# Relative-position attention on one Trainium2 core: the keys' position scores turned into the score banks ahead of the score products

## The chip, the cores and the metric

The kernel runs on one NeuronCore of a Trainium2 chip. The metric is the device time in microseconds (us) of one execution, lower is better. TensorE (PE, with PEld for its weight loads), VectorE (DVE), ScalarE (ACT), GpSimd (POOL) and the DMA queue of SyncE (SP) run beside each other and meet at semaphores.

## The reference, cut to what matters

One perceiver layer: a cross attention, a relative-position self attention and a soft mixture of experts, each added to x. The change lies in the self attention. B = 16 sequences of S = 64 tokens, D = 512, H = 16 heads of 32:

```python
scores = jnp.einsum('bhsd,bhkd->bhsk', q, k) / jnp.sqrt(hd * 3)
c2p = jnp.einsum('bhsd,hkd->bhsk', q, pos_k)          # then gathered along the relative position
scores = scores + c2p / bias_scale
p2c = jnp.einsum('bhsd,hkd->bhsk', k, pos_q)          # gathered too, with keys and queries swapped
scores = scores + p2c.swapaxes(-1, -2) / bias_scale
probs = softmax(scores)
ctx = jnp.einsum('bhsk,bhkd->bhsd', probs, v)
```

So each score is the sum of three terms: a product of a query and a key, the query's position score c2p, and the key's position score p2c, which is computed with the keys as rows and has to be transposed.

## The kernel before, in words

The 1024 tokens lie in T = 8 tiles of 128 tokens, two sequences each. The kernel goes through phases, each a block that all engines enter and leave together: queries, context, projections (`phase_projections`), attention (`phase_attention`, from L1103), norms, routing, experts. Each PSUM bank holds 128 x 512 f32. In the attention, four banks (`s_banks`) hold scores, one for each head of a group of four, two (`p_banks`) take transposes, two (`o_banks`) the attended values.

Position scores c2p and p2c were written to DRAM by the phase before and come back shifted by the row: SP loads c2p of a tile (L187) and p2c of a tile (two loads, L193), three tiles ahead in three buffers (`NREL` = 3). Tiles 0 to 2 are issued in the phase before; the load of tile t from 3 on waits until the scores of tile t-3 are read (`sc_ready`). All three loads of a tile count on one semaphore, `rel_loaded`.

For tile t:

- TensorE, `scores(t)`: 64 matmuls of 32 rows by 64 columns (L1163), 16 to a bank; the first of each bank and half of the partitions starts the bank (`start=(g == 0)`). Then 8 transposes of p2c, 128x128 each, two to a bank, are accumulated on top (L1168), and the second of each bank reports the bank (`sc_done`). It waits for `sc_ready` of the whole tile before (the banks are free) ahead of the products, and for `rel_loaded` ahead of the transposes.
- VectorE adds c2p while it reads each bank into `sc` (L1230, four times, each counts one on `sc_ready`), and takes the maximum after each two (L1238, `hsmax`).
- GpSimd subtracts the maximum (L1148), ScalarE takes the exponential (L1277, `pr`).
- TensorE, `turn_probs(t)`: 8 transposes of `pr` into `p_banks` (L1182), which ScalarE copies to `prT` (L1264).
- TensorE, `attend(t)`: 64 matmuls of 64x64 by 64x33 with V (L1196) into `o_banks`, reported once (`pv_done`). The 33rd column is the sum of the probabilities.
- VectorE takes the reciprocals (L1248, `hsrec`) and multiplies (L1251, `hatt`, `att_ready`).
- TensorE, `turn_attended(t)`: 4 transposes of `hatt` into `p_banks[0]` (L1208), which ScalarE copies to `AT` (L1269). It waits for `att_ready` of its tile, for the first half of the next tile's `prT` (same bank) and for the `AT` before.

The order of each engine is written out by hand, as a loop over turns. TensorE in turn t does `turn_probs(t-2)`, `scores(t)`, `turn_attended(t-3)`, `attend(t-2)`. VectorE in turn t does the four adds and two maxima of tile t, and only then, in order, the reciprocals and the multiplication of tile t-2. So the `hatt` that `turn_attended(t-3)` of turn t needs is the last thing that VectorE does in turn t-1. ScalarE in turn t does `prT` of tile t-2, `AT` of tile t-3, `pr` of tile t-1.

Of the kernel before, what the change touches and what calls it, by code (L numbers as in the profile page):

```python
# [14 lines left out]
P = 128  # L15
B = 16
S = 64
# [3 lines left out]
T = TOK // P  # L21
# [4 lines left out]
G = H // 4  # L26
# [1076 lines left out]
def phase_attention(nc, a, sem, retire, sb, over, bank, ident, QTn, KTh, V2, c2p, p2c, AT,  # L1103
# [11 lines left out]
    s_banks, p_banks, o_banks = bank[0:4], bank[4:6], bank[6:8]  # L1115

    sc_done = sem("hsc_done")
# [11 lines left out]
    NR = 3  # L1129
    NREL = len(c2p)  # L1130

    with nc.Block() as block:
        @block.sync
        def _(sp):

            sp.dma_start(Wo[:, :, :], a["hWo"].rearrange("(c p) n -> p c n", p=P)).then_inc(wo_loaded, 16)
            for t in range(NREL, T):
                sp.wait_ge(sc_ready, 4 * (t - NREL + 1))
                load_c2p(sp, t)
                load_p2c(sp, t)  # L1140
# [11 lines left out]

        @block.tensor
        def _(pe):
            def scores(t):
                if t:
                    pe.wait_ge(sc_ready, 4 * t)
                for g in range(G):
                    x, y = g // 2, g % 2
                    for b in range(2):  # L1160
                        for h in range(4):
                            rows = slice(32 * h, 32 * h + 32)
                            pe.matmul(s_banks[h][64 * b:64 * b + 64, (2 * y + x) * S:(2 * y + x + 1) * S],  # L1163
                                      QTn[rows, g, (2 * t + b) * S:(2 * t + b + 1) * S],
                                      KTh[rows, g, :, 2 * t + b, :], start=(g == 0), stop=False, skip_group_check=True)
                pe.wait_ge(rel_loaded[t % NREL], 16 * NR * (t // NREL + 1))
                for q in range(8):
                    last = pe.matmul(s_banks[q // 2][:, (q % 2) * P:(q % 2 + 1) * P], p2c[t % NREL][:, :, :, q],  # L1168
                                     ident[:, :], start=False, stop=(q % 2 == 1), is_transpose=True,
                                     skip_group_check=True)  # L1170
                    if q % 2:
                        last.then_inc(sc_done, 1)

            def turn_probs(t):
                for k in range(2):
                    pe.wait_ge(pr_ready, 2 * t + k + 1)
                    if t:
                        pe.wait_ge(prT_ready, 2 * (t - 1) + k + 1)
                    if k == 0 and t >= 2:
                        pe.wait_ge(AT_ready, t - 1)  # L1180
                    for q in range(4 * k, 4 * k + 4):
                        last = pe.transpose(p_banks[k][:, (q % 4) * P:(q % 4 + 1) * P], pr[t % 2][:, q, :, :],  # L1182
                                            ident[:, :])
                    last.then_inc(pr_turned, 1)

            def attend(t):
                if t:
                    pe.wait_ge(att_ready, 2 * t)
                for q in range(8):
                    if q % 4 == 0:  # L1190
                        pe.wait_ge(prT_ready, 2 * t + q // 4 + 1)
                    s = 4 * (q % 2) + q // 2
                    for b in range(2):
                        for x in range(2):
                            rows = slice(64 * x, 64 * x + 64)
                            last = pe.matmul(o_banks[x][64 * b:64 * b + 64, s * (HD + 1):(s + 1) * (HD + 1)],  # L1196
                                             prT[t % 2][rows, q, 64 * b:64 * b + 64],
                                             V2[rows, t, b, s, :], start=True, stop=True)
                last.then_inc(pv_done, 1)

            def turn_attended(t):

                pe.wait_ge(att_ready, 2 * (t + 1))
                pe.wait_ge(prT_ready, 2 * min(t + 1, T - 1) + 1)
                if t:
                    pe.wait_ge(AT_ready, t)
                for c in range(NC):
                    last = pe.transpose(p_banks[0][:, c * P:(c + 1) * P],  # L1208
                                        att[t % 2][:, c // 2, 4 * (c % 2):4 * (c % 2) + 4, :], ident[:, :])
                last.then_inc(att_turned, 1)  # L1210

            for t in range(T + 3):
                if 2 <= t < T + 2:
                    turn_probs(t - 2)
                if t < T:
                    scores(t)
                if t >= 3:
                    turn_attended(t - 3)
                if 2 <= t < T + 2:
                    attend(t - 2)  # L1220

# [648 lines left out]
```

## Time and profile before

| what | us |
|---|---|
| median of 3 runs | 523.03 |
| lowest and highest of them | 520.24, 527.88 |
| the profiled execution | 524.61 |
| its span in the profile | 522.8 |
| attention's first and last TensorE group start in it | 293.97, 342.47 |

Read it like this: all rows come from the profiled execution, whose time is 1.8 us over its span. Starts are counted from the beginning of the span. The end that the profile gives for a matmul is modelled, so the distance between the starts of two groups is the firmer number. A row of a timeline merges neighbouring instructions of one line and engine.

### The profile page before, as it was taken

The page shows a single profiled execution, that of the slowest core. Times are in us where ns is not written, and L with a number is a line of the kernel's source. Part 1 is how long each engine was busy: PE and PEld are TensorE (multiplying, and loading weights), DVE is VectorE, ACT ScalarE, POOL GpSimd, SP SyncE. Part 2 cuts the span into 40 slices and gives each one's busy share as a digit, 9 for nine tenths or more (in the row PEclk, how much of TensorE's full clock was granted, in tenths as well). Part 3 has the DMA queues.
Part 4 walks back from the last instruction along what each step waited for, and adds up shares of the span by engine and source line. Part 5 has one row for each costly group of instructions (what it writes and reads, how often), then busy time and mean ns, then how long its engine had stood idle before and what let it go on. Part 6 is the DMA issues. An engine that isn't in the chain of part 4 may idle for free. (4 is left out here: it accounts for less than half of the span.)

```text
span 522.8 us, 9294 instructions
## 1 busy us (share of the span) xinstructions
PE 464.9 (89%) x3720; PEld 323.6 (62%) x3720; DVE 265.2 (51%) x560; ACT 179.6 (34%) x364; POOL 169.0 (32%) x148
## 2 busy tenths in 40 slices
PE   6999988999977999889999688869795888999997
PEld 2476854433325887778888577748574666864444
DVE  3847133323328754241246687749775783015555
ACT  0423133322244424231320134643243575234332
POOL 0006143224003437043000143355563441007773
PEclk9999999999997999989869899979899799999999
DMA  8991061799854000094285375055001303300111
GB/s 269 303 396 58 1 267 55 322 372 426 334 192 144 1 1 0 1 317 168 57 308 121 116 216 156 4 178 226 0 1 32 132 0 99 144 0 21 42 40 61
DMA packets 23227, 72.97 MB, mean 140 GB/s; under 512 B 2320, under 2 KB 3856, under 8 KB 19728
## 3 DMA queue, kind: packets, MB, share of 16 engines
q1 hardware_dynamic: 23184, 72.38, 39.3%
q8 instruction: 29, 0.48, 0.4%
q14 instruction: 14, 0.11, 0.1%
HBM read 60.84 MB, written 11.53 MB: 138 GB/s over the span
## 5 line engine op out<-in xcount | busy, mean ns | idle before, releaser
L1715 POOL TENSOR_TENSOR so_lo<-so,so_hi 128x512 fp32r<-128x512 f32 x28 | 35.2, 1292 | 45.8 <-ACT so_hi L1793 45.8
L1148 POOL TENSOR_TENSOR sc<-sc,hsmax 128x512 f32<-128x512 f32 x16 | 16.7, 1044 | 79.7 <-DVE hsmax L1238 79.7
L1806 DVE TENSOR_TENSOR so<-bank,M 128x512 f32<-128x512 f32 x32 | 22.1, 692 | 38.7 <-PE bank L1750 35.4
L1793 ACT ACTIVATE so_hi<-so 128x512 fp32r<-128x512 f32 x32 | 20.2, 633 | 30.1 <-DVE so L1806 25.5
L645 PE MATMUL bank<-ctx,probT 128*64 128x512 f32 x128 | 29.2, 598 | 0.0
L1738 PE MATMUL bank<-SI,WR 128*128 128x256 f32 x128 | 27.9, 380 | 1.4 <-PEq L1551 1.4
L595 POOL TENSOR_SCALAR mask_bias<-mask 128x512 f32<-128x512 uint8 x8 | 11.9, 1490 | 52.8 <-DVE sm L687 38.2
L1738 PEld LDWEIGHTS bank<-SI,WR 128*128 128x128 f32 x128 | 24.2, 190 | 5.0 <-issue 1.8
L844 POOL TENSOR_TENSOR xA_lo<-AT,xA_hi 128x512 fp32r<-128x512 f32 x8 | 10.7, 1334 | 42.5 <-ACT xA_hi L1064 42.5
L1393 PE MATMUL bank<-MU,XNT 128*128 128x256 f32 x64 | 16.9, 411 | 5.9 <-ACT XNT L1444 3.5
L1230 DVE TENSOR_TENSOR sc<-bank,c2p 128x256 f32<-128x256 f32 x32 | 17.4, 584 | 8.3 <-PE bank L1168 8.3
L1049 DVE COPY qp<-bank 128x288 f32<-128x288 f32 x32 | 13.2, 453 | 16.3 <-PE bank L949 16.0
L687 DVE TENSOR_TENSOR sm<-bank,mask_bias 128x512 f32<-128x512 f32 x8 | 5.5, 692 | 31.1 <-PE bank L626 31.1
L626 PE MATMUL bank<-ctxT,QT 128*64 128x512 f32 x80 | 19.0, 600 | 2.3 <-ACT ctxT L717 1.6
L325 PE MATMUL bank<-WR 128*128 128x512 f32 x32 | 16.6, 680 | 4.7 <-DMA WR<-in_xWk 4.7
L1571 POOL TENSOR_SCALAR c_bd<-ce,crec 64x256 f32<-64x256 f32 x16 | 14.8, 923 | 15.5 <-DVE crec L1655 11.1
L1057 DVE TENSOR_TENSOR V<-bank,hbv 64x256 f32<-64x256 f32 x32 | 13.5, 422 | 11.6 <-PE bank L53 10.9
L315 POOL TENSOR_TENSOR xWfc_lo<-WR,xWfc_hi 128x512 fp32r<-128x512 f32 x4 | 5.5, 1408 | 41.8 <-PE bank L333 41.8
L1610 PE MATMUL bank<-dT,XN 64*128 64x256 f32 x128 | 17.7, 420 | 1.3 <-DVE SI L1665 1.3
L645 PEld LDWEIGHTS bank<-ctx,probT 128*64 128x64 f32 x128 | 8.6, 136 | 15.5 <-issue 15.5
L1393 PEld LDWEIGHTS bank<-MU,XNT 128*128 128x128 f32 x64 | 12.3, 202 | 8.7 <-ACT XNT L1444 4.7
L680 DVE COPY ctxT<-bank 128x512 f32<-128x512 f32 x12 | 8.2, 689 | 16.4 <-PE bank L610 16.3
(243 smaller groups left out, 1115.2 us busy)
## 6 DMA issues: line engine op xcount, KB each, us to landing
ctx<-in_ctx SPq DMA_DIRECT2D x16, 1024.0 KB, 9.5
ctxTw<-in_ctxT SPq DMA_DIRECT2D x6, 1024.0 KB, 9.9
scr_c2p<-qp SPq DMA_DIRECT2D x8, 576.0 KB, 6.6
scr_p2c<-qp SPq DMA_DIRECT2D x8, 576.0 KB, 5.8
ctxT<-in_ctxT SPq DMA_DIRECT2D x4, 1024.0 KB, 10.5
c2p<-scr_c2p SPq DMA_DIRECT2D x8, 512.0 KB, 4.1
p2c<-scr_p2c SPq DMA_DIRECT2D x16, 256.0 KB, 5.2
WR<-in_w SPq DMA_DIRECT2D x1, 4096.0 KB, 15.2
```

The source lines that it names most:

```text
L325: last = pe.matmul(m1_banks[i][:, :], Wq[:, c, i * P:(i + 1) * P], Wk[:, c, :], start=(c == 0), stop=(c == NC - 1))
L626: last = pe.matmul(s_banks[t % 2][64 * b:64 * b + 64, :], QT[:, c, t * P + 64 * b:t * P + 64 * b + 64], ctxT[t][:, b, c, :], start=(c == 0 ...
L645: last = pe.matmul(o_bank[64 * b:64 * b + 64, :], probT[t % 2][:, k, 64 * b:64 * b + 64], ctx[t % 3][:, b, k, :], start=(k == 0), stop=(k ...
L1148: pool.tensor_tensor(pairs, pairs, smax[t % 2][:, 8 * k:8 * k + 8].unsqueeze(2).broadcast_to([P, 8, S]), ALU.subtract).then_inc(shifted, 1)
L1230: dve.tensor_tensor(sc[t % 2][:, 2 * h:2 * h + 2, :, :], s_banks[h][:, 0:4 * S].rearrange("p (y x j) -> p y x j", y=2, x=2), c2p[t % NREL] ...
L1393: last = pe.matmul(bank[6][:, 0:ES], XNT[t % 2][:, c, :], MU[:, c, :], start=(c == 0), stop=(c == NC - 1))
L1571: pool.tensor_scalar(c_bd[t % 2][q, :, :, b, :].rearrange("p g e s -> p (g e) s"), ce[t % 2][q, :, :, :].rearrange("p g e s -> p (g e) s") ...
L1610: last = pe.matmul(si_banks[k][:, (c % 2) * ES:(c % 2 + 1) * ES], XN[q, t, c * P:(c + 1) * P], dT[t % 2][q, :], start=True, stop=True)
L1715: eng.tensor_tensor(so_lo[n % NSO][:, :], so[n % NSO][:, :], so_hi[n % NSO][:, :].bitcast(F32), ALU.subtract).then_inc(ready, 1)
L1738: last = pe.matmul(bank[e % 4][:, 0:B * SL], W1[:, e, c, :], SI[:, c, e, :, :], start=(c == 0), stop=(c == NC - 1))
L1793: act.activation(so_hi[n % NSO][:, :], so[n % NSO][:, :], ACT.Copy).then_inc(so_hi_ready, 1)
L1806: dve.tensor_tensor(so[n % NSO][:, :], bank[g][:, :], b2x[:, g, :], ALU.add).then_inc(so_ready, 1)
```

## The change

`scores` is split in two. The new `shifts(t)` holds both waits and the 8 transposes of p2c, which now start the banks (`start=(q % 2 == 0)`) and leave them open. `scores(t)` holds the 64 products alone, which are added on top, and the last products of each bank report it (`sc_done`). In a turn, TensorE does `turn_probs(t-2)`, `shifts(t)`, `turn_attended(t-3)`, `scores(t)`, `attend(t-2)`: the three kinds of 128x128 transposes stand together, and `turn_attended` with its waits is ahead of the score products. Nothing changes on the other engines.

```diff
-            def scores(t):
+            def shifts(t):
+
                 if t:
                     pe.wait_ge(sc_ready, 4 * t)
+                pe.wait_ge(rel_loaded[t % NREL], 16 * NR * (t // NREL + 1))
+                for q in range(8):
+                    pe.matmul(s_banks[q // 2][:, (q % 2) * P:(q % 2 + 1) * P], p2c[t % NREL][:, :, :, q],
+                              ident[:, :], start=(q % 2 == 0), stop=False, is_transpose=True, skip_group_check=True)
+
+            def scores(t):
                 for g in range(G):
                     x, y = g // 2, g % 2
                     for b in range(2):
                         for h in range(4):
                             rows = slice(32 * h, 32 * h + 32)
-                            pe.matmul(s_banks[h][64 * b:64 * b + 64, (2 * y + x) * S:(2 * y + x + 1) * S],
-                                      QTn[rows, g, (2 * t + b) * S:(2 * t + b + 1) * S],
-                                      KTh[rows, g, :, 2 * t + b, :], start=(g == 0), stop=False, skip_group_check=True)
-                pe.wait_ge(rel_loaded[t % NREL], 16 * NR * (t // NREL + 1))
-                for q in range(8):
-                    last = pe.matmul(s_banks[q // 2][:, (q % 2) * P:(q % 2 + 1) * P], p2c[t % NREL][:, :, :, q],
-                                     ident[:, :], start=False, stop=(q % 2 == 1), is_transpose=True,
-                                     skip_group_check=True)
-                    if q % 2:
-                        last.then_inc(sc_done, 1)
+                            last = pe.matmul(s_banks[h][64 * b:64 * b + 64, (2 * y + x) * S:(2 * y + x + 1) * S],
+                                             QTn[rows, g, (2 * t + b) * S:(2 * t + b + 1) * S],
+                                             KTh[rows, g, :, 2 * t + b, :], start=False, stop=(g == G - 1),
+                                             skip_group_check=True)
+                            if g == G - 1 and b:
+                                last.then_inc(sc_done, 1)
@@
                 if 2 <= t < T + 2:
                     turn_probs(t - 2)
                 if t < T:
-                    scores(t)
+                    shifts(t)
                 if t >= 3:
                     turn_attended(t - 3)
+                if t < T:
+                    scores(t)
                 if 2 <= t < T + 2:
                     attend(t - 2)
```

## Rows read from the trace of the kernel before

**Rows 1.** The page, part 1: busy time of each engine.
```profile
PE 464.9 (89%) x3720; PEld 323.6 (62%) x3720; DVE 265.2 (51%) x560; ACT 179.6 (34%) x364; POOL 169.0 (32%) x148
```

**Rows 2.** Waits, 290 to 345 us: who waited for whom, total, times, longest.
```profile
DVE sc L1230 <- PE bank L1168: 8.3, 8, 1.7
...
PE bank L1196 <- issue: 3.1, 3, 1.7
...
PE bank L1163 <- issue: 0.8, 2, 0.6
```

**Rows 3.** Timeline, 323 to 332 us: start, us, engine, line, op, idle before.
```profile
323.14 1.10 DVE L1230 TENSOR_TENSOR sc<-bank,c2p 128x256 f32<-128x256 f32 x2
...
324.26 1.09 PE L1182 MATMUL bank<-ident,pr 128*128 128x128 f32 x8
...
325.28 0.78 PEld L1163 LDWEIGHTS bank<-KTh,QTn 32*64 32x64 f32 x64 [0.17 <-issue]
325.29 0.91 PE L1163 MATMUL bank<-KTh,QTn 32*64 32x64 f32 x64
...
326.13 1.16 PE L1168 MATMUL bank<-ident,p2c 128*128 128x128 f32 x8
326.65 1.08 DVE L1230 TENSOR_TENSOR sc<-bank,c2p 128x256 f32<-128x256 f32 x2 [0.78 <-PE bank L1168]
...
327.12 0.60 PE L1208 MATMUL bank<-ident,hatt 128*128 128x128 f32 x4
...
327.65 1.14 PE L1196 MATMUL bank<-V,prT 64*64 64x33 f32 x64
...
328.38 1.09 DVE L1230 TENSOR_TENSOR sc<-bank,c2p 128x256 f32<-128x256 f32 x2
...
328.93 0.94 PEld L1182 LDWEIGHTS bank<-ident,pr 128*128 128x128 f32 x8 [0.25 <-ACT pr L1277]
...
330.34 0.75 DVE L1251 TENSOR_TENSOR hatt<-bank,hsrec 128x256 f32<-128x256 f32 x2
...
331.84 1.08 DVE L1230 TENSOR_TENSOR sc<-bank,c2p 128x256 f32<-128x256 f32 x2 [0.74 <-PE bank L1168]
```

**Rows 4.** Timeline, 335 to 339 us, a turn without scores.
```profile
335.53 0.76 DVE L1251 TENSOR_TENSOR hatt<-bank,hsrec 128x256 f32<-128x256 f32 x2
...
336.34 0.66 PE L1208 MATMUL bank<-ident,hatt 128*128 128x128 f32 x4 [1.05 <-DVE hatt L1251]
...
336.93 1.14 PE L1196 MATMUL bank<-V,prT 64*64 64x33 f32 x64
...
338.13 0.28 DVE L1248 RECIPROCAL hsrec<-bank 128x8 f32<-128x8 f32 x2 [1.84 <-PE bank L1196]
```

**Rows 5.** Timeline, 293 to 305 us, the first three tiles.
```profile
293.97 0.90 PE L1163 MATMUL bank<-KTh,QTn 32*64 32x64 f32 x64 [2.14 <-PEq L814]
...
295.33 1.06 DVE L1230 TENSOR_TENSOR sc<-bank,c2p 128x256 f32<-128x256 f32 x2 [1.68 <-PE bank L1168]
...
298.14 1.28 PE L1163 MATMUL bank<-KTh,QTn 32*64 32x64 f32 x64 [1.89 <-DVE sc L1230]
...
299.35 1.97 PE L1168 MATMUL bank<-ident,p2c 128*128 128x128 f32 x8
...
300.08 1.08 DVE L1230 TENSOR_TENSOR sc<-bank,c2p 128x256 f32<-128x256 f32 x2 [1.27 <-PE bank L1168]
...
302.94 0.91 PE L1163 MATMUL bank<-KTh,QTn 32*64 32x64 f32 x64 [0.18 <-DVE sc L1230]
...
304.31 1.09 DVE L1230 TENSOR_TENSOR sc<-bank,c2p 128x256 f32<-128x256 f32 x2 [0.70 <-PE bank L1168]
```

**Rows 6.** Windows: stretch, us, busy time by engine, PEclk, DMA share, GB/s.
```profile
298.10:302.90 4.80, 4.62 (x80) 4.27 (x80) 3.46 (x6) 1.95 (x4) 2.12 (x3) 0.56 0.79 228
```

**Rows 7.** The tile p2c: its loads, and their time to landing.
```profile
L193 SPq DMA_DIRECT2D p2c<-scr_p2c x16: 579/607/617, 274.3 to 319.6; - x16
...
DMA to landing us min/median/max: 3.8/5.2/6.0
```

## The prediction

> **What bounds the kernel now.** I read the page first, for the engines' shares, then the waits of the attention, then its timeline, one turn at a time. TensorE is busy for 89% of the span [rows 1], but that is an average over seven phases. The change touches one, some 49 us long, and there the question is which cycle of waits sets the length of a turn. In the wait list the telling entry is a small one: VectorE waits for the p2c transposes 8 times, once per tile, 8.3 us in all [rows 2].
>
> One undisturbed turn [rows 3]: TensorE starts `turn_probs` at 324.26, the products at 325.29, the p2c transposes at 326.13, `turn_attended` at 327.12, `attend` at 327.65, and could start the next `turn_probs` at about 328.68, where the weight loads wait 0.25 us for ScalarE's `pr`. That is 1.03 + 0.84 + 0.99 + 0.53 + 1.28 = 4.67 us. VectorE starts the adds at 326.65 and the next tile's at 331.84, 5.19 us later, of which it waits 0.74. So TensorE (with ScalarE's 0.25) is the bound by a little, and VectorE has under a microsecond to spare. That spare time is what I follow.
>
> **The change part by part.** No instruction is added or removed: 64 products, 8 + 8 + 4 transposes, 64 products with V per tile stay, and so do all waits. What changes is what stands between two waits.
>
> *The distance from free banks to full banks.* Both kernels may touch the banks only when all four adds of the tile before are done. Before, two groups follow until VectorE can start: in tile 2, products at 302.94, VectorE at 304.31, 1.37 us [rows 5]. (It needs only the first bank's two transposes.) After, the order is p2c transposes, then `turn_attended`, then products, and the first bank is full only with the last products. Transposes up to the next kind: 1.10 us (1.03 for `turn_probs`, whose busy time is 1.09 against 1.16, rows 3). Products until VectorE starts: 0.91 busy and some 0.03 for the signal; the same relation is 1.14 busy and 1.20 to the waiting reciprocal for `attend` [rows 4]. I take 0.94. So without `turn_attended` it is 1.10 + 0.94 = 2.04 us in place of 1.37, that is 0.67 more.
>
> *The wait that moves.* `turn_attended(t-3)` needs `hatt` of its tile, which VectorE makes last in its turn: after the fourth add come the second maximum, the reciprocals and `hatt`. From the end of the fourth add, 328.38 + 1.09 = 329.47, to the end of `hatt`, 330.34 + 0.75 = 331.09, are 1.62 us [rows 3]. Before, TensorE reached `turn_attended` about 1.8 us behind the point where the banks were free (0.84 + 0.99), and usually started later than that, so `hatt` was always there; it never cost anything while there were scores to do. After, TensorE arrives there with only the p2c transposes in between, 0.99 us behind the free banks, and has to wait 0.6 to 0.7 us. Behind the waiting instruction stand the 64 products, and VectorE waits for these. So a loop closes that runs through VectorE's whole turn:
>
> - adds of a tile, first start to fourth end: 329.47 - 326.65 = 2.82 [rows 3]
> - from there to `hatt` done: 1.62 [rows 3]
> - signal to TensorE: 335.53 + 0.76 = 336.29 to 336.34, 0.05 [rows 4]
> - `turn_attended` to the start of the next group: 336.93 - 336.34 = 0.59 [rows 4]
> - products until VectorE's first add: 0.94
>
> The sum is 6.02 us per turn. It holds for the turns with both parts, t = 3 to 7. From the first add of tile 2 (304.31) to that of tile 7 (331.84) the kernel took 27.53 us before [rows 5, 3]; five turns of 6.02 are 30.1. That is +2.6 us. The average before was 5.5, not 5.19, since some turns hold pauses that the profile can't explain: three inside `attend`, 3.1 us in all, the longest 1.7, and two ahead of or inside the products, 0.8 in all [rows 2]. In the new order TensorE stands idle for 6.02 - 4.56 = 1.46 us per turn, and `attend` lies ahead of that idle time, so I count such a pause as swallowed. If none were, they would add 3.1 + 0.8 = 3.9: bounds 0 and +3.9, and I take 0 as `attend` is off the new loop.
>
> *The first three tiles.* No `turn_attended` yet, so each costs the longer distance alone. Tile 2: +0.67. Tile 1 runs at a mean granted clock of 0.56 [rows 6], near the lower of TensorE's two levels (1.2 GHz), after TensorE had been idle between tile 0 and tile 1; the products take 1.28 us and the p2c transposes 1.97 there [rows 5]. So transposes and then products take about 1.90 + 1.33 = 3.2 us against 300.08 - 298.14 = 1.94: +1.3. Tile 0 is at 1.36 before [rows 5]; 2.04, with a little of the products at the low clock, makes +0.8. Bounds for the three together: 2.0 if the clock is up (3 x 0.67), 3.6 if tile 2 is slow as well. I take 2.8, as the idle time ahead of tile 1 stays.
>
> *The chain after the last scores.* From the first add of tile 7 to `turn_attended(5)` is 336.34 - 331.84 = 4.50 us in both, the way through VectorE; nothing is gained or lost behind it.
>
> *The wait for p2c, now ahead of the products.* The last load is issued at 319.6 and lands within 6.0 us, by 325.6 [rows 7]; its tile's turn begins near 330. The load of a tile is released by the adds three tiles back, so in both orders it has two turns and more. Cost nothing, hidden by those turns; without this cover it would be under a microsecond per tile, since the products stood ahead of it for 0.84 [rows 3].
>
> *What TensorE gains.* `turn_probs` to `shifts` needs no change of shape. Ahead of the products the weight loads stood idle 0.17 us, cause "issue" [rows 3]. New sum by groups: 0.92 + 0.99 + 0.53 + 0.84 + 1.28 = 4.56 against 4.67, 0.11 per turn. And `pr` on ScalarE now has the products and `attend` as its cover, so the 0.25 goes. Both are worth nothing here, because the new idle time of 1.46 takes them in. The Trainium skill speaks for the change at this point: by "TensorEngine Tiling (Array Packing)", Key Properties, changing the tiling mode drains the TensorE, and a turn now has three changes in place of four. By that rule the turn would be shorter; by the rows above it is longer, as a loop through VectorE sets it.
>
> **Sum.** 2.8 + 2.6 = 5.4 us more: 524.6 + 5.4 = 530.0 for the profiled execution, which lay 1.6 over the median of the runs; on the median, 523.0 + 5.4 = 528.4 us.
>
> **The rivals.**
>
> A. *TensorE stays the bound, and the change is a small gain.* For: it is the busiest engine, and per turn it saves 0.11 to 0.17 and ScalarE's 0.25. It decides if the distance from the fourth add to `hatt` is covered by the p2c transposes and what stands ahead, that is if TensorE comes to `shifts` more than 1.62 - 0.99 = 0.6 us after the banks are free. In rows 3 it comes to the products 1.05 us behind the fourth add (323.14 + 1.10 = 324.24, to 325.29), which speaks for it; but this lateness lasts only while TensorE's own turn is the longer one, and 4.56 is not over 6.02. Time: 8 x 0.17 + 3 x 0.25 = 2.1 less, 520.9 us. This is the side of no loss.
>
> B. *The clock falls in the longer idle time.* TensorE would be idle for a quarter of each turn, and it did lose its clock at tile 1 after idling for two microseconds. Against: the pause of 1.7 us [rows 2] did not bring it down. At the lower level the groups take products 1.28 and transposes 1.97 for eight [rows 5], a sum near 7.0 us per turn in place of 5.5: (7.0 - 5.5) x 5 + 2.8 = 10.3 more, 533.3 us. The Trainium skill ("TensorE: Matmul & The Clock Gate", the part on the clock gate) makes the clock a matter of how busy the array has lately been; by that rule the idle quarter could cost the clock, and tile 1 agrees with it.
>
> C. *The loop is as I have it, but the unexplained pauses fall on it.* `turn_attended` and the products now lie on the loop, and a pause there is paid in full. Time: up to 3.9 more, 532.3; with half of it, 530.4.
>
> **How the numbers follow.** Forecast 0.60, A 0.13, B 0.10, C 0.17. What a measurement of this kernel can tell from no change is about 2%, 10.5 us. Forecast, A and C lie within it (B just short of it), so "within 2%" gets 0.92, slower by more 0.07 (most of it from B with the longer pauses), faster by more 0.01. The range: the forecast's own is 525.5 to 531.5 (3.6 to 2.0 for the first tiles, and the median's own spread); it is stretched to 521 for most of A's side and to 534 for B and C.
>
> **What would show it.** In the profile after, (1) TensorE waits for `hatt` ahead of L1208 in turns 3 to 7, some 0.6 to 0.7 us each; (2) from one first add to the next 6.0 us; (3) VectorE's wait for scores, now put down to L1163, grows from 8.3 to about 8.3 + 5.4 = 13.7 us; (4) the first add of tile 0 comes 2.0 us or so after the attention's first matmul instead of 1.36; (5) TensorE's wait for ScalarE's `pr` is gone. I am wrong if TensorE does not wait for `hatt` there, if the turns stay near 5.2 us, or if the stretch outside the attention changes by more than a microsecond or two.

## The result, and the profile after

The changed kernel takes 534.3 us (median of 6, 533.37 to 536.38) against 524.44 (median of 6, 520.24 to 527.88), a ratio of 1.0215 with a 95% interval of 1.0174 to 1.0256. (The ratios here and below come from fast runs alone and are not the quotient of the two medians, which is 1.019 here.) It is slower, as forecast; whether by more than 2%, the interval leaves open. The medians lie 9.9 us apart where 5.4 were forecast, and 534.3 lies just outside the range. The forecast stood on the median of three runs, 523.03. With six runs that is 1.4 higher, so of the 5.9 us between 528.4 and 534.3, 1.4 are the base and 4.5 the size of the effect.

The page of the changed kernel, part 1, answers to [rows 1]: the same instructions, 3.4 us more of TensorE.

```profile
PE 468.3 (88%) x3720; PEld 327.2 (62%) x3720; DVE 265.0 (50%) x560; ACT 179.6 (34%) x364; POOL 168.8 (32%) x148
```

The waits of its attention, 290 to 355 us, answer to [rows 2]. VectorE's wait for the scores has nearly doubled, and a wait of TensorE for `hatt` stands beside it.

```profile
DVE sc L1235 <- PE bank L1170: 16.2, 8, 2.7
...
PE bank L1199 <- issue: 5.2, 3, 2.6
...
PE bank L1211 <- DVE hatt L1256: 4.7, 5, 2.4
```

One undisturbed turn of the changed kernel (timeline; L1185 is `turn_probs`, L1161 the p2c transposes, L1211 `turn_attended`, L1170 the products, L1199 `attend`), against [rows 3]:

```profile
333.09 1.11 DVE L1235 TENSOR_TENSOR sc<-bank,c2p 128x256 f32<-128x256 f32 x2 [1.55 <-PE bank L1170]
334.10 1.10 PE L1185 MATMUL bank<-ident,pr 128*128 128x128 f32 x8
...
335.96 1.16 PE L1161 MATMUL bank<-ident,p2c 128*128 128x128 f32 x8 [0.77 <-DVE sc L1235]
...
336.78 0.76 DVE L1256 TENSOR_TENSOR hatt<-bank,hsrec 128x256 f32<-128x256 f32 x2
337.59 0.65 PE L1211 MATMUL bank<-ident,hatt 128*128 128x128 f32 x4 [0.47 <-DVE hatt L1256]
...
338.18 0.91 PE L1170 MATMUL bank<-KTh,QTn 32*64 32x64 f32 x64
...
339.08 1.10 DVE L1235 TENSOR_TENSOR sc<-bank,c2p 128x256 f32<-128x256 f32 x2 [1.54 <-PE bank L1170]
```

These rows show the loop: VectorE's adds, then `hatt` done at 337.54, then at once `turn_attended` at 337.59, the products at 338.18, and VectorE again at 339.08. From 333.09 that is 5.99 us, where 6.02 was worked out. TensorE waits twice in it, 0.77 us for VectorE's adds and 0.47 for `hatt`.

The first three tiles, and the end of the stage, against [rows 5, 4]:

```profile
293.49 1.13 PE L1161 MATMUL bank<-ident,p2c 128*128 128x128 f32 x8 [2.14 <-PEq L814]
...
294.55 1.29 PE L1170 MATMUL bank<-KTh,QTn 32*64 32x64 f32 x64
...
304.67 1.97 PE L1161 MATMUL bank<-ident,p2c 128*128 128x128 f32 x8 [0.94 <-DVE sc L1235]
...
307.85 1.08 DVE L1235 TENSOR_TENSOR sc<-bank,c2p 128x256 f32<-128x256 f32 x2 [2.51 <-PE bank L1170]
...
316.53 0.31 PE L1199 MATMUL bank<-V,prT 64*64 64x33 f32 x4 [1.65 <-issue]
...
323.29 0.65 PE L1199 MATMUL bank<-V,prT 64*64 64x33 f32 x27 [2.56 <-issue]
...
323.87 1.09 PE L1185 MATMUL bank<-ident,pr 128*128 128x128 f32 x8
...
328.51 0.94 PE L1199 MATMUL bank<-V,prT 64*64 64x33 f32 x49 [1.00 <-issue]
...
343.57 0.66 PE L1211 MATMUL bank<-ident,hatt 128*128 128x128 f32 x4 [2.39 <-DVE hatt L1256]
...
345.43 1.72 PE L1185 MATMUL bank<-ident,pr 128*128 128x128 f32 x8
...
350.82 0.66 PE L1211 MATMUL bank<-ident,hatt 128*128 128x128 f32 x4 [1.13 <-DVE hatt L1256]
```

Windows of the same kernel, the granted clock third from the right, against [rows 6]:

```profile
303.00:306.00 3.00, 2.06 (x10) 1.66 (x9) 2.30 (x4) 1.74 (x3) 1.62 (x2) 0.50 0.33 71
...
346.00:349.00 3.00, 3.00 (x45) 2.36 (x44) 0.36 (x2) 1.79 (x3) 0.00 (x0) 0.50 0.00 0
```

The clock was already low in tile 0 (the products took 1.29 us there, not 0.91), stayed low into tile 2 (the p2c transposes took 1.97 us), and was low again after the 2.39 us in which TensorE waited for `hatt` in the turn after the last scores (`turn_probs` 1.72 us in place of 1.09). The pause of 2.56 us inside `attend` did not bring it down: `turn_probs` behind it took 1.09.

I cut the attention at two points, the first add of tile 2 and that of tile 7, for every kernel of the study (the third row has its times from one run of the kernel and its ratio from more). Each number is a difference of two starts in that kernel's timeline; "start" and "end" are the first group of TensorE and the last `turn_attended` (L1208, 342.47 before; L1211, 350.82 after).

| kernel | start to tile 2 | tile 2 to 7 (five turns) | tile 7 to end | sum | ratio to before [95%] |
|---|---|---|---|---|---|
| before | 10.34 | 27.53 | 10.63 | 48.50 | |
| changed | 14.36 | 31.23 | 11.74 | 57.33 | 1.0215 [1.0174, 1.0256] |
| p2c first, turn_attended behind the products | 13.93 | 26.15 | 10.64 | 50.72 | 1.0029 [0.9989, 1.0070] |
| before, turn_attended early | 10.63 | 35.18 | 10.58 | 56.39 | 1.0136 [1.0058, 1.0214] |
| changed, hatt before the maximum | 14.36 | 30.88 | 9.90 | 55.14 | 1.0088 [1.0045, 1.0130] |
| changed, turn_attended a turn later | 12.99 | 32.92 | 10.08 | 55.99 | 1.0140 [1.0090, 1.0189] |
| changed, no reloads | 14.53 | 29.85 | 12.89 | 57.27 | 1.0124 [1.0056, 1.0192] |
| before, no reloads | 10.55 | 23.27 | 10.63 | 44.45 | 0.9893 [0.9817, 0.9969] |
| changed, filler | 11.74 | 33.97 | 12.70 | 58.41 | 1.0114 [1.0059, 1.0169] |
| changed, filler, no reloads | 11.86 | 29.84 | 12.81 | 54.51 | 1.0094 [1.0051, 1.0136] |
| before, spread loads | 10.35 | 28.52 | 10.63 | 49.50 | 0.9984 [0.9953, 1.0015] |
| before, filler | 10.48 | 30.99 | 10.62 | 52.09 | 0.9990 [0.9953, 1.0028] |
| before, both | 10.48 | 28.12 | 10.63 | 49.23 | 0.9986 [0.9951, 1.0022] |

The changed kernel loses 4.02 + 3.70 + 1.11 = 8.83 us in the attention. Its span is longer by 531.6 - 522.8 = 8.8, so all of the loss is here. Each row of the table is one execution, and executions differ in their pauses and outside the attention too: its start lies anywhere between 290.99 and 294.10 us, though the code ahead of it is the same in all thirteen kernels. So a stage's sum goes along with the ratio of many runs only roughly, and clean turns are what I compare.

### The profile page after: what moved, and what is told of

Its sections match the earlier page's. It is cut to its first block and busy times, and to the rows that moved or that the text cites. A ratio compares the mean times of both kernels' runs of the same rounds, so it can differ in the third digit from the quotient of the medians.

```text
span 531.6 us, 9301 instructions
## 1 busy us (share of the span) xinstructions
PE 468.3 (88%) x3720; PEld 327.2 (62%) x3720; DVE 265.0 (50%) x560; ACT 179.6 (34%) x364; POOL 168.8 (32%) x148
## 5 line engine op out<-in xcount | busy, mean ns | idle before, releaser
L1235 DVE TENSOR_TENSOR sc<-bank,c2p 128x256 f32<-128x256 f32 x32 | 17.2, 580 | 16.2 <-PE bank L1170 16.2
L1161 PE MATMUL bank<-ident,p2c 128*128 128x128 f32 x64 | 10.6, 317 | 7.2 <-DVE sc L1235 5.1
```

Source lines behind the costliest of these rows:

```text
L1235: dve.tensor_tensor(sc[t % 2][:, 2 * h:2 * h + 2, :, :], s_banks[h][:, 0:4 * S].rearrange("p (y x j) -> p y x j", y=2, x=2), c2p[t % NREL] ...
```

## The experiments

**p2c transposes first, turn_attended behind the products again.**

```diff
                 if t < T:
                     shifts(t)
+                    scores(t)
                 if t >= 3:
                     turn_attended(t - 3)
-                if t < T:
-                    scores(t)
```

> The p2c transposes still come ahead of the products, but turn_attended stands behind the products again, as in the kernel before. Theory (a loop through VectorE's hatt and the moved wait sets the turns): no wait of TensorE for hatt in turns 3 to 7, the loop is 2.82 + 0.05 + 1.10 + 0.94 = 4.9 us, so TensorE and its pauses set the turn again: 27 to 28 us from the first add of tile 2 to that of tile 7 (31.2 in the changed kernel, 27.5 before). The first three tiles stay late, +3 to +4 us. Time 3 to 4 us over the kernel before, 6 under the changed one. Rival (it is the products as the last group ahead of VectorE, or starting the banks with transposes, that costs): turns stay near 6.0 us, 31 us for the five, time within 1 us of the changed kernel.

It took 526.54 us beside 525.35, no difference that can be told (1.0029, 0.9989 to 1.0070). The same kernel once more, for a timeline:

> The same kernel as the run with the p2c transposes first and turn_attended behind the products, for its timeline. Its time there was 526.5 us beside 525.4 of the kernel before. Theory: no wait of TensorE for hatt in turns 3 to 7, five turns from the first add of tile 2 to that of tile 7 in 26 to 28 us; the first three tiles as in the changed kernel, 13 to 14.4 us to the first add of tile 2 if the clock falls there, 11.9 if not. Rival: turns near 6.0 us and the time made good elsewhere.

```profile
327.30 1.16 PE L1161 MATMUL bank<-ident,p2c 128*128 128x128 f32 x8
...
328.39 0.96 PE L1170 MATMUL bank<-KTh,QTn 32*64 32x64 f32 x64
...
329.28 0.66 PE L1211 MATMUL bank<-ident,hatt 128*128 128x128 f32 x4
329.29 1.09 DVE L1234 TENSOR_TENSOR sc<-bank,c2p 128x256 f32<-128x256 f32 x2 [0.42 <-PE bank L1170]
```

No wait for `hatt`, and clean turns of 4.89 us, the 4.9 of the theory. Starting the banks with transposes and adding the products costs the turns nothing to speak of; the moved `turn_attended` is what costs there. The first tiles are nearly as late as in the changed kernel (13.93), as expected, but the five turns took 26.15 us, 1.4 less than in the kernel before, where 27 to 28 had been expected. The time came out 1.2 us over the kernel before, not the 3 to 4 of the theory.

**The kernel before, with turn_attended ahead of the scores.**

```diff
-                if t < T:
-                    scores(t)
                 if t >= 3:
                     turn_attended(t - 3)
+                if t < T:
+                    scores(t)
```

> The kernel before (products first, then the p2c transposes added), only with turn_attended ahead of scores. Theory: TensorE waits for hatt in turns 3 to 7 with nothing but turn_probs ahead of it; the loop is 2.82 + 1.62 + 0.05 + 0.59 + 1.37 = 6.45 us, 32.2 us for the five turns, +4.7 over before, the first three tiles unchanged (10.3 us to the first add of tile 2). Time 4.5 to 6 us over before. Rival (the order of the two halves of a score bank is what costs): time within 1 us of before.

```profile
333.83 0.76 DVE L1251 TENSOR_TENSOR hatt<-bank,hsrec 128x256 f32<-128x256 f32 x2
334.64 0.66 PE L1208 MATMUL bank<-ident,hatt 128*128 128x128 f32 x4 [1.76 <-DVE hatt L1251]
```

1.0136, or 531.13 us beside 525.35. The turns are 6.46, 6.58, 9.05, 6.45 and 6.64 us; the clean ones are the 6.45 that was worked out, and the 9.05 holds a pause of 2.75 us. So the moved wait alone makes the turns long: the order inside the score banks is untouched here.

**VectorE makes hatt ahead of its second maximum, in the changed kernel.**

```diff
-                        if h % 2:
+                        if h == 1:
                             k = h // 2
...
                                           ).then_inc(att_ready, 1)
+                if t < T:
+                    dve.wait_ge(sc_ready, 4 * t + 4)
+                    dve.tensor_reduce(smax[t % 2][:, 8:16],
+                                      sc[t % 2][:, 4:8, :, :].rearrange("p a x j -> p (a x) j"),
+                                      AX_X, ALU.max).then_inc(smax_ready, 1)
```

> The changed kernel, with VectorE taking the reciprocals and hatt ahead of its second maximum in each turn. Theory: hatt comes 0.61 us sooner behind the fourth add, the loop shrinks from 6.02 to 5.4 us, the five turns from 31.2 to about 28 us (27.0 and the pauses), and the chain behind the last scores by another 0.6: 3 to 4 us under the changed kernel, 5 to 6 over before. Rival (TensorE's own groups and pauses set the changed kernel's turns): no change in the five turns; or the later maximum delays pr and the time goes up.

```profile
308.63 1.16 PE L1161 MATMUL bank<-ident,p2c 128*128 128x128 f32 x8 [0.60 <-DVE sc L1235]
308.73 0.76 DVE L1256 TENSOR_TENSOR hatt<-bank,hsrec 128x256 f32<-128x256 f32 x2
...
309.63 0.60 PE L1211 MATMUL bank<-ident,hatt 128*128 128x128 f32 x4
...
340.45 0.66 PE L1211 MATMUL bank<-ident,hatt 128*128 128x128 f32 x4 [1.68 <-DVE hatt L1256]
...
342.31 1.18 PE L1185 MATMUL bank<-ident,pr 128*128 128x128 f32 x8
```

1.0088, against 1.0215 of the changed kernel, some 6.7 us less. In this clean turn of 5.27 us, `hatt` is there when TensorE arrives (309.49, `turn_attended` at 309.63), so the loop no longer goes through it. But the five turns took 30.88, not 28: with less idle time in a turn, pauses of 2.33, 2.56 and 1.83 us cost more of their length (turns of 6.88, 7.12, 6.32). Behind the last scores the order on TensorE is that of the changed kernel, but it waits 1.68 us for `hatt` where that waited 2.39. The clock stays at its upper level (`turn_probs` 1.18 us, not 1.72), and the last stretch takes 9.90 us, not 11.74.

**turn_attended one turn later, with three hatt buffers.**

```diff
-                if t >= 3:
-                    turn_attended(t - 3)
+                if t >= 4:
+                    turn_attended(t - 4)
```

(with `hatt` indexed by t % 3, and the waits for `prT`, `AT` and `att_turned` moved by one tile)

> The changed kernel with turn_attended one turn later still (tile t-4 in turn t) and a third hatt buffer, so that its hatt is over a turn old. Theory: no wait for hatt, the loop is 2.82 + 0.05 + 0.99 + 0.59 + 0.94 = 5.4 us, turn 3 without turn_attended 4.9: five turns 26.5 to 28 us, and about 1 us more behind the last tile: 2.5 to 4 us under the changed kernel. Rival: the turns stay at 6.0 us.

```profile
310.71 0.91 PE L1170 MATMUL bank<-KTh,QTn 32*64 32x64 f32 x64
...
311.69 1.07 DVE L1235 TENSOR_TENSOR sc<-bank,c2p 128x256 f32<-128x256 f32 x2 [0.50 <-PE bank L1170]
...
316.05 1.97 PE L1185 MATMUL bank<-ident,pr 128*128 128x128 f32 x8 [3.36 <-issue]
...
328.67 0.89 PE L1199 MATMUL bank<-V,prT 64*64 64x33 f32 x45 [2.07 <-issue]
329.50 1.97 PE L1185 MATMUL bank<-ident,pr 128*128 128x128 f32 x8
```

1.0140. The clean turns are 4.94 (turn 3) and 5.30 (turns 5 and 7), as expected, but turns 4 and 6 are 9.14 and 8.25, with pauses of 3.36 and 2.07 us, each with the clock low behind it (`turn_probs` took 1.97 us both times). The loop theory holds, and the forecast of the five turns missed by 5 us, by the pauses. So these had to be understood.

**Without the reloads, in both kernels.** The loads of c2p and p2c for tiles 3 to 7 are left out, and the values of tiles 0 to 2 are used again.

```diff
             for t in range(NREL, T):
                 sp.wait_ge(sc_ready, 4 * (t - NREL + 1))
-                load_c2p(sp, t)
-                load_p2c(sp, t)
...
-                pe.wait_ge(rel_loaded[t % NREL], 16 * NR * (t // NREL + 1))
+                pe.wait_ge(rel_loaded[t % NREL], 16 * NR)
```

> The changed kernel without the loads of c2p and p2c for tiles 3 to 7 (it leaves these out and uses the values of tiles 0 to 2 again). Theory: the unexplained pauses of TensorE in attend go with this DMA traffic; then every turn is 5.96 to 6.03 us, five turns 29.9 us (31.2 with the loads), 1.3 us less. Rival (the pauses belong to TensorE's own program, whatever the queues carry): three pauses of 1.0 to 2.6 us stay, and the five turns stay at 31 us.

> The kernel before without the same loads (it leaves out those of c2p and p2c for tiles 3 to 7). Theory: the pauses go, and TensorE's own groups with ScalarE's pr set each turn, 4.8 to 5.2 us, five turns 25 to 26 us (27.5 with the loads), 2 us less; the distance to the changed kernel without the loads is then about 4 us in the five turns, against 2.6 that the prediction had. Rival: the five turns stay at 27.5 us.

A turn of the changed kernel without them, and of the kernel before without them:

```profile
334.44 0.66 PE L1209 MATMUL bank<-ident,hatt 128*128 128x128 f32 x4 [0.46 <-DVE hatt L1254]
...
335.93 1.10 DVE L1233 TENSOR_TENSOR sc<-bank,c2p 128x256 f32<-128x256 f32 x2 [1.54 <-PE bank L1168]
```

```profile
320.17 1.08 DVE L1228 TENSOR_TENSOR sc<-bank,c2p 128x256 f32<-128x256 f32 x2 [0.30 <-PE bank L1166]
...
324.93 1.08 DVE L1228 TENSOR_TENSOR sc<-bank,c2p 128x256 f32<-128x256 f32 x2 [0.32 <-PE bank L1166]
```

No pause is left in the five turns of either. The changed kernel's are 5.94 to 5.98 us each. Those of the kernel before are 4.37, then 4.64 to 4.76: shorter than the 4.8 to 5.2 expected, as there was a small pause even in the turn of [rows 3] that I took for undisturbed. Its products stand in two pieces, and from their start to the p2c transposes at 331.31 it is 1.27 us in place of 0.84:

```profile
330.04 0.80 PE L1163 MATMUL bank<-KTh,QTn 32*64 32x64 f32 x50
...
331.01 0.37 PE L1163 MATMUL bank<-KTh,QTn 32*64 32x64 f32 x14 [0.18 <-issue]
```

So, with one profile of each kernel, the loads cost the kernel before 27.53 - 23.27 = 4.3 us in five turns, and the changed one 31.23 - 29.85 = 1.4. Without them the change costs 530.92 - 518.27 = 12.65 us, more than the 9.9 with them: the new idle time does swallow pauses, about two thirds of them.

**Filler in the idle time of the changed kernel's first tiles.**

```diff
+            def filler(n):
+                for _ in range(n):
+                    pe.matmul(o_banks[0][:, 0:P], ident[:, :], ident[:, :], start=True, stop=True)
...
+                if t == 2:
+                    filler(4)
                 if t < T:
                     shifts(t)
...
                 if t < T:
                     scores(t)
+                if t == 0:
+                    filler(6)
```

> The changed kernel with ten extra 128x128 matmuls of the identity into a free bank, six behind the products of tile 0 and four behind the first turn_probs, where TensorE stands idle. Theory (the low clock in tiles 1 and 2 comes from the idle time between them, and costs 1.1 us a tile): the granted clock is at its upper level in tile 2 at least, and the first add of tile 2 comes 1.1 to 2.3 us sooner than the 14.4 us of the changed kernel. Rival (the clock falls from the idle time ahead of tile 0, and the filler comes too late): the clock stays low through tile 1, no gain or up to 1 us lost there as the filler runs slowly.

Windows of this kernel (each filler matmul shows as two records), and its products of tile 0:

```profile
295.11 0.91 PE L1170 MATMUL bank<-KTh,QTn 32*64 32x64 f32 x64
...
297.00:300.00 3.00, 1.71 (x22) 1.40 (x21) 2.45 (x5) 0.63 (x1) 1.45 (x2) 1.00 0.58 190
...
303.00:306.00 3.00, 2.24 (x92) 2.06 (x96) 1.59 (x4) 1.05 (x2) 1.89 (x2) 1.00 0.68 213
```

The clock stays at its upper level (1.00, 2.4 GHz) in tiles 1 and 2, and the first add of tile 2 comes at 11.74 us in place of 14.36: tile 1 and tile 2 take 4.89 each. That is 2.6 us less at the upper clock. Of these, 2.2 lie in tiles 1 and 2, where the filler works. The other 0.4 lie in tile 0 (first add after 1.96 us, not 2.34), where the clock stayed up ahead of the first filler, so the filler did not do that. In its profiled execution a pause of 3.18 us makes one turn 10.05 us long, so the gain does not show in its sum. The ratio is 1.0114, some 5 us under that of the changed kernel, of which the filler in the first tiles explains 2.2; the rest stays open.

**Filler and no reloads together, in the changed kernel** (both edits from above).

> The changed kernel with the filler and without the loads for tiles 3 to 7 (left out, the values of tiles 0 to 2 are used again). No pauses and, in the first tiles, no low clock: the first add of tile 2 comes 11.7 us behind the first group (14.4 in the changed kernel), five turns take 29.9 us. This is the loop by itself: 2.0 us over the kernel before without these loads in the first three tiles, 6.6 in the five turns. Rival: the clock falls elsewhere in the attention, since TensorE idles a quarter of each turn.

Two windows, then the first adds of tiles 2 and 3:

```profile
294.00:297.00 3.00, 3.00 (x77) 2.76 (x77) 0.98 (x2) 1.08 (x1) 0.00 (x0) 0.70 0.47 163
...
300.00:303.00 3.00, 2.91 (x81) 2.50 (x80) 2.12 (x4) 1.80 (x3) 0.90 (x2) 1.00 0.03 5
...
305.69 1.09 DVE L1241 TENSOR_TENSOR sc<-bank,c2p 128x256 f32<-128x256 f32 x2 [1.32 <-PE bank L1168]
...
311.66 1.09 DVE L1241 TENSOR_TENSOR sc<-bank,c2p 128x256 f32<-128x256 f32 x2 [1.54 <-PE bank L1168]
```

11.86 and 29.84 us, as expected: against the kernel before without the loads, 1.3 more in the first tiles (2.0 expected) and 6.6 more in the five turns. "No low clock" was not met: the clock fell in tile 0 (0.70 from 294 to 297 us) and was back at 1.00 from 300 us, tiles 1 and 2 taking 4.82 and 4.85. So the clock falls before there is any idle time between tiles; what the filler does is to bring it back sooner. The third stretch was not in my expectation, and the rival had it: 12.81 against 10.63. That stretch is long in all four kernels that keep the changed kernel's order on TensorE and VectorE (11.74 to 12.89 us), and in none of the nine others (9.90 to 10.64).

**Can the pauses be had back in the kernel before?** The loads spread over the turn, filler behind the scores of tile 0, and both (`load_p2c` takes the half to load here):

```diff
                 sp.wait_ge(sc_ready, 4 * (t - NREL + 1))
                 load_c2p(sp, t)
-                load_p2c(sp, t)
+                sp.wait_ge(shifted, 2 * (t - NREL + 1))
+                load_p2c(sp, t, 0)
+                sp.wait_ge(pr_ready, 2 * (t - NREL + 1))
+                load_p2c(sp, t, 1)
```

```diff
                 if t < T:
                     scores(t)
+                if t == 0:
+                    filler(6)
```

> The kernel before, with the three loads of a tile spread over a turn: c2p when the adds are done as before, the first p2c load when GpSimd has subtracted, the second when ScalarE has made pr. Theory (TensorE's pauses come from the loads standing together in the queues): the pauses shrink, of the 4.2 us that five turns lost to the loads (27.5 against 23.3) one to two come back. Rival (it is the amount of traffic, not its bunching): no change, or the pauses move.

> The kernel before, with six extra 128x128 matmuls of the identity behind the scores of tile 0. Theory: the clock stays at its upper level through tiles 0 to 2, the first add of tile 2 comes 9.6 to 9.8 us behind the first group in place of 10.3, so 0.6 us less, within what the times can tell. Rival (filler delays the scores of tile 1): 0.5 us more.

> Both, spread loads and filler, in the kernel before. If both help, 1.5 to 2.5 us under it; it would then be the fastest of all that keep the reference's work.

Ratios of 0.9984, 0.9990 and 0.9986, each with an interval that holds 1: no gain that can be told. With the loads spread the pauses are still there (1.48 and 1.72 us), and with the filler the first add of tile 2 came at 10.48, not 9.7. Both expectations of a gain failed. The filler ran at the lower clock and delayed the products of tile 1 by 0.6 us, as its rival had it (the adds of tile 0 ended at 296.62):

```profile
294.88 2.44 PE L1176 MATMUL bank<-ident 128*128 128x128 f32 x12
...
297.25 0.91 PE L1163 MATMUL bank<-KTh,QTn 32*64 32x64 f32 x64
```

From these products to VectorE it then took 1.37 us, not 1.94, and the two cancel. Spreading the loads did not remove the pauses. No version here that does the reference's work beats the kernel before.

## Why the prediction was wrong in size

*The loop through hatt: right.* 6.02 us per turn forecast, 5.96 to 5.99 in the clean turns, and moving `turn_attended` alone makes it (6.45 against 6.45) or unmakes it (4.89 against 4.9). It sets the five turns, which are 3.7 of the 8.8 us.

*Five turns, +2.6 forecast, +3.7 measured.* The step that failed is "I take 0", that the pauses were swallowed. Two turns were longer by 0.2 and 1.2 than a clean one, together 1.4 us, within the bounds of 0 and 3.9. A pause was swallowed only as far as the idle time of a turn reaches: of the pauses of 1.65, 2.56 and 1.00 us inside `attend`, about 1.4, 1.4 and all were taken in. The reading of [rows 3] was off too: taken as undisturbed at 5.19 us, the turn is 4.75 without the loads, and the 1.28 for `attend` in its sums of 4.67 and 4.56 already held ScalarE's 0.25. Neither entered the forecast, which used the whole 27.53.

*The first three tiles, +2.8 forecast, +4.0 measured, over the bound of 3.6.* Tile 0 was +1.0 (0.8 forecast). Tile 1 was right (3.18 us from transposes to VectorE, 3.2 forecast). The term that failed is tile 2, +0.67 forecast and +1.8 measured: it was taken at the upper clock, ran at 0.50, and took the same 3.18. The bound was added wrongly as well: with tile 2 slow, the prediction's own figures give 0.8 + 1.3 + (3.2 - 1.37) = 3.9, not 3.6. It also had the clock fall in the idle time between tile 0 and tile 1. Both traces have it low in tile 0 already, behind the 2.14 us in which TensorE waited ahead of it: in the kernel before, the p2c transposes of tile 0 took 1.44 us, not 1.16.

```profile
294.81 1.44 PE L1168 MATMUL bank<-ident,p2c 128*128 128x128 f32 x8
```

TensorE then idles while VectorE adds, and in the changed kernel the clock came back a tile later (0.64 from 306 to 309 us, against 0.61 from 300 to 303 before). Work in that idle time, the filler, kept the clock up or brought it back sooner, and gave 2.2 us. With the clock up, tile 2 is 0.66 us longer than before (4.89 against 4.23), which is the longer distance of 0.67.

*"Nothing is gained or lost behind it": wrong, +1.1.* The first 4.5 us of that chain were right (343.57 - 339.08 = 4.49). But TensorE's idle time in it is longer, 2.39 us against 1.05 [rows 4], as its own groups end sooner in the new order; then its clock fell and the next groups ran slowly. This is rival B at a place that I had not looked at. That the longer idle time brings the clock down is the likeliest reading of four kernels against nine, and the kernel with `hatt` before the maximum, which shortened the wait to 1.68 us and kept its clock, speaks for it. It is not shown: no run filled that gap, and the pause of 2.56 us in the changed kernel left the clock up, so the length of one idle stretch does not decide it alone.

*Rival A* (TensorE stays the bound) fell with the first turn. What stands at a change of tiling, which spoke for it, is small here: 0.17 us in which the weight loads stood idle at the upper clock, in both kernels. One change fewer saves TensorE at most 0.2 us a turn, and the new order adds 1.2 of waiting. *Rival B* in the turns 3 to 7 did not happen: the clock was 1.00 in the windows between 309 and 343 us. It was not far off: in the kernel before with `turn_attended` early, whose turns hold one wait of 1.76 us, the `attend` at 337.97 behind the last of them took 1.79 us, not 1.14. *Rival C* came at a third of its price but not by its mechanism: the pauses stood inside `attend`, off the loop, and cost what the idle time could not take in.

*What would show it:* VectorE's wait grew to 16.2 us (13.7 forecast), the first add of tile 0 came after 2.34 us (2.0), the wait for `pr` went. The wait for `hatt` stood in turns 3, 6 and 7 (0.47, 0.24, 0.47 by TensorE's own row, 0.66 and 0.43 by its weight loads), and not in 4 and 5, where a pause in `attend` had delayed TensorE past it.

## What to carry to other kernels

Before a group is moved ahead of another on an in-order engine, ask who makes its input, and how late in its own turn: here VectorE made `hatt` last, and moving its reader ahead of the products put VectorE's whole turn and TensorE's products in one loop. Add up that loop from the starts of the trace, and then look separately, row by row for the clock, at the stretches where the pipeline fills and drains, since idle time and clock differ there from the steady turn. A turn taken for undisturbed should be checked against others without the traffic: 5.19 was 4.75.

## What the runs showed of the hardware that was not expected

- TensorE's pauses without a releaser depend on the DMA traffic. With the reloads (five tiles of 1 MB each) they were up to 3.4 us long; without these loads none was seen in the five turns of three kernels. Spread over a turn they still came with pauses of 1.48 and 1.72 us. In the kernel before three pauses stand 126 matmuls apart: a turn has 148, and the groups behind them have 3, 25 and 47 of 64 left. The Trainium skill ("Runtime: NRT & Kernel Launch", Instruction fetch mechanics) says that the instructions come by DMA in blocks of 256, which agrees with 126 matmuls, their 126 weight loads and a few waits (252 of the 256 are matmuls and weight loads). By its word the crossing is mostly hidden; here the pauses cost the kernel before 4.3 us in five turns. The trace has a DMA queue for instructions, q8. It moved blocks of 16 KB (0.11 MB in 7) with the loads and without them. Its line (packets, MB, share of the DMA engines) from 293 to 330 us, in the kernel before and in the same kernel without the reloads:

```profile
q8 instruction: 7, 0.11, 1.3%
...
q8 instruction: 8, 0.13, 1.4%
```

A block starts 2.3 to 2.9 us ahead of each of the three resumes in the kernel before (near 310.8, 315.6 and 321.1, for 313.18, 318.49 and 323.43). That TensorE waited for these blocks, held up by the loads, fits all of this; no run shows it by itself.
- Transposes and products up to VectorE's start took 3.18 us at a granted clock of 0.50, and 2.05 us at 1.00 (298.85 to 300.90 with the filler).
- Ten matmuls of no use made tiles 1 and 2 of the changed kernel 2.2 us shorter; six in the kernel before made its first three tiles no shorter (10.48 us against 10.34).
